# Running maxima of absolute values in a bit-linear FFN: VectorE takes every second pair of units itself

## The chip, the cores and the metric

One core of a Trainium2 chip runs the whole kernel. The metric is the device time of one execution in microseconds; a kernel's time is the median of its runs. Times inside an execution come from one profiled execution of the same program, in microseconds from the start of its span.

## What is computed

A Flamingo block: gated cross-attention with a learned temperature, then a gated FFN whose two linear layers are quantised. The change lies in the FFN. Cut to that:

```python
def act_quant(x):
    scale = 127.0 / clip(max(abs(x), axis=-1), 1e-05)      # one scale per token
    return clip(round(x * scale), -128, 127) / scale

h = bit_linear(layernorm(x), w1)          # (8, 100, 512) -> (8, 100, 2048)
h = depthwise_conv1d(h, conv_w, conv_b)   # 3 taps along the 100 tokens
h = silu(h)
x = x + tanh(g_ffn) * bit_linear(h, w2)   # act_quant(h) needs max |h| over 2048
```

The second layer can't start on a token before the largest absolute value among its 2048 hidden units is known.

## The kernel before

Five engines run their own instruction lists, written out by hand, and meet by semaphores; each engine takes its list strictly in order.

The FFN holds hidden units on partitions and tokens on the free dimension. The 8 sequences are cut in two halves of 4 (400 tokens), and the 2048 hidden units in 16 blocks of 128. So there are 32 units of work, numbered n (first half 0 to 15, second half 16 to 31), and 16 pairs k of units 2k and 2k+1. A tile of a pair is 128x800.

For each unit TensorE multiplies (`hidden`, line 855; 8 matmuls) into one of five banks. ScalarE takes the middle tap and the bias into a buffer `conv` (`centre`, six buffers), and for odd units also one neighbour's tap into `side` (`neighbour`). VectorE adds the other taps out of the bank (`add_neighbours`, line 1521): two passes for an even unit, one for an odd one, whose third tap GpSimd adds from `side` (the loop that ends at line 559). Then ScalarE does the SiLU of the pair into `g_act` (`silu`), one turn of its list later, and the absolute values of the pair into `g_size` (`sizes`), two turns later. VectorE takes the running maximum over pairs into `g_abs` (`larger`, line 1538), also two turns later, behind the odd unit's `add_neighbours`. A turn of ScalarE's list for pair k is: `centre(2k)`, `sizes(k-2)`, `centre(2k+1)`, `neighbour(2k+1)`, `silu(k-1)`.

After the last pair of a half, VectorE takes the larger of the two blocks of `g_abs` into `g_top` (line 1545). TensorE transposes it (`transpose_tops`: for the first half behind unit 21, for the second behind the seventh block of the second layer), VectorE makes the token scales, and TensorE spreads them over the partitions. VectorE then scales and rounds `g_act` to `g_q` (`round_hidden`), block by block, and TensorE multiplies `g_q` with the second layer's weights (`out_tile`, line 900). The last two calls of `larger` and the second `g_top` lie between the first rounding steps of the first half; behind them VectorE only rounds and writes outputs. `link` makes VectorE wait for the end of an instruction before the next one starts.

Of the kernel before, what the change touches and what calls it, by code (L numbers as in the profile page):

```python
# [10 lines left out]
ALU = mybir.AluOpType  # L11
# [9 lines left out]
def flamingo_block(  # L21
# [31 lines left out]
    FT = f_w1.shape[2] // P  # L53
# [11 lines left out]
    NH = HB * SQ  # L65
# [10 lines left out]
    with ExitStack() as ctx:  # L76
# [4 lines left out]
        def sem(name):  # L81
            return ctx.enter_context(nc.semaphore(name))
# [109 lines left out]
        def overlay(words, *tensors):  # L192

            over = ExitStack()
            if words:
                sb(over, f"room_{tensors[0][0]}", [P, words])
            made = [sb(over, *t) for t in tensors]
            over.close()
            return made
# [22 lines left out]
        g_act, g_size, conv, g_abs, side = overlay(  # L222
            0, ("g_act", [P, FT, NT]), ("g_size", [P, 2, 2, NH]), ("conv", [P, 6, NH]), ("g_abs", [P, 2, NH]), ("side", [P, 2, NH]))
# [22 lines left out]
        c1_done, silu_done, size_done = sem("c1_done"), sem("silu_done"), sem("size_done")  # L246
# [9 lines left out]
        tok_done, yt_lo_done, c3_done, g_abs_done = (sem(n) for n in ("tok_done", "yt_lo_done", "c3_done", "g_abs_done"))  # L256
# [20 lines left out]
        class Chain:  # L277
# [5 lines left out]
            def link(self, ins):  # L283
                self.n += 1
                ins.then_inc(self.sem, 1)
                self.eng.wait_ge(self.sem, self.n)
# [649 lines left out]
        def _(act):  # L936
# [293 lines left out]

            def sizes(k):

                act.wait_ge(silu_done, k + 1)
                if k >= 2:
                    act.wait_ge(g_abs_done, k - 1)
                half, f = divmod(2 * k, FT)
                nc.scalar.activation(g_size[:, k % 2], g_act[:, f : f + 2, NH * half : NH * (half + 1)],  # L1237
                                     ACT.Abs).then_inc(size_done, 1)

            for k in range(FT):  # L1240
                centre(2 * k)
                if k >= 2:
                    sizes(k - 2)
                centre(2 * k + 1)
                neighbour(2 * k + 1)
                if k:
                    silu(k - 1)
                if k == 1:
                    deviations(4, B - 1, B)
                    normalise(B - 1)  # L1250
                if k == 4:
                    tokens_high(B - 1)
            sizes(FT - 2)
            silu(FT - 1)
            sizes(FT - 1)

        @block.vector
        def _(dve):
            chain = Chain(dve, dve_step)
            link = chain.link  # L1260
# [276 lines left out]

            def larger(k):

                dve.wait_ge(size_done, k + 1)  # L1540
                t = g_size[:, k % 2]
                dve.tensor_tensor(g_abs[:], t if k % 8 == 0 else g_abs[:], t, ALU.max).then_inc(g_abs_done, 1)
                dve.wait_ge(g_abs_done, k + 1)
                if k % 8 == 7:
                    dve.tensor_tensor(g_top[k // 8][:], g_abs[:, 0], g_abs[:, 1], ALU.max).then_inc(top_done, 1)
# [28 lines left out]
            for n in range(2 * FT):  # L1574
                add_neighbours(n)
                if n % 2 and n >= 5:
                    larger((n - 5) // 2)
                if n == 0:
                    outputs_low(B - 1)
                if n == 2:  # L1580
                    residual(B - 1)
                if n == 3:
                    inverse_deviations(4, B - 1, B)
                if n == 4:
                    quantise(B - 1)
                if n == 9:
                    tokens_low(B - 1)
                if n == 22:
                    token_scales(0, HEAD_BANK)
            dve.wait_ge(h_ready, 2 * FT)  # L1590
            round_hidden(0, 0, 2, 3)
            larger(FT - 2)
            round_hidden(0, 2, 4, 3)
            larger(FT - 1)
            round_hidden(0, 4, 8, 3)
            token_scales(1, 6)
# [58 lines left out]
```

## Time and profile before

| | |
|---|---|
| median of 3 runs | 770.49 us (768.63 to 772.88) |
| profiled execution | 771.21 us, of which its span 768.1 us |
| FFN's 32 units, from the first conv on ScalarE to the first g_q | 658.6 to 723.5 us |
| first g_top ends | 701.0 us |
| second g_top ends | 729.7 us |
| last g_q ends | 760.8 us |

In the rows below times are us unless marked ns. PE is TensorE's matmul, PEld its weight load, DVE is VectorE, ACT ScalarE, POOL GpSimd. L12 is line 12 of the kernel. `out<-in` are the program's names. PEclk is the granted clock of TensorE as a share of full speed (1.00 is 2.4 GHz, 0.50 is 1.2 GHz). An engine's idle time costs nothing unless something on the path to the end waits for it.

### The profile page before, as it was taken

The numbers are of one execution on the slowest core, as the hardware profiler recorded it, in microseconds if no ns is written. First come the engines' busy times: TensorE is split into PE (matmuls) and PEld (weight loads), VectorE is DVE, ScalarE is ACT, GpSimd is POOL, SyncE is SP. The second block draws the span as 40 slices with busy tenths as digits, with TensorE's granted clock in tenths as the row PEclk, the third lists the DMA queues.
The fourth block names the chain that finished last, engine by engine and source line by source line (L and its number), as shares of the span: only waits on it lengthen the run. The fifth ranks groups of instructions, "written<-read, shape, count | busy, mean of one in ns | idle before, by whom it ended". The sixth has DMA issues, their size and how long they took to land.

```text
span 768.1 us, 13090 instructions
## 1 busy us (share of the span) xinstructions
PE 637.8 (83%) x4902; PEld 533.2 (69%) x4902; DVE 516.8 (67%) x1074; ACT 404.7 (53%) x718; POOL 350.9 (46%) x341
## 2 busy tenths in 40 slices
PE   0766946999899899889899989989964877987786
PEld 0766825888788788779779868878852656876642
DVE  6953369587387577667838747757754766388987
ACT  0234564566366456556536636645652568598700
POOL 9500125068148437616905823852575557233300
PEclk9978965999999999999999999999976885898899
DMA  9377961631621622343162161152536004000002
GB/s 249 128 254 195 263 205 56 203 117 34 225 78 41 209 97 70 113 146 118 33 226 96 51 228 61 59 167 99 198 80 204 28 1 137 1 1 0 1 19 67
DMA packets 51169, 87.57 MB, mean 114 GB/s; under 512 B 14942, under 2 KB 42718, under 8 KB 49058
## 3 DMA queue, kind: packets, MB, share of 16 engines
q1 hardware_dynamic: 43076, 73.02, 29.4%
q10 hardware_dynamic: 8030, 13.72, 5.6%
q8 instruction: 38, 0.62, 0.4%
q14 instruction: 25, 0.20, 0.1%
HBM read 41.35 MB, written 4.92 MB: 60 GB/s over the span
## 4 chain that ended last, share of the span: by engine, by line
PE 56%; DVE 17%; ACT 10%; DMA 6%; issue 4%; POOL 3%; SPq 1%; ACTq 1%; POOLq 0%; DVEq 0%
PE psum L568 33%; PE psum L669 8%; PE psum L654 6%; PE psum L686 5%; DMA w_seen<-in_f_w 3%; DMA k<-kl 3%; DVE neg_max L1279 2%; DVE g_act L1565 2%; PE psum L901 2%; POOL e_sum L448 2%; DVE e_stats L1285 1%; DVE g_q L1566 1%; ACT w_seen L965 1%; ACT e L1013 1%; ACT g_size L1237 1%
## 5 line engine op out<-in xcount | busy, mean ns | idle before, releaser
L448 POOL TENSOR_TENSOR e_sum<-e_sum,e 128x400 f32<-128x400 f32 (+1 forms) x128 | 134.3, 1049 | 64.9 <-ACT e L1025 58.7
L1279 DVE TENSOR_REDUCE neg_max<-psum 100x1 f32<-100x722 f32 x128 | 114.3, 893 | 69.3 <-PE psum L654 69.3
L1013 ACT ACTIVATE e<-psum,neg_max 100x722 f32<-100x722 f32 x128 | 110.2, 863 | 80.2 <-DVE neg_max L1279 79.5
L1285 DVE BATCH_NORM_STATS2 e_stats<-e 100x6 f32<-100x361 f32 x256 | 123.4, 525 | 8.9 <-ACT e L1013 8.8
L568 PE MATMUL psum<-ctx_lo,wk_hi 128*128 128x360 f32 (+1 forms) x256 | 90.9, 355 | 24.4 <-POOL ctx_lo L425 24.4
L448 POOL TENSOR_TENSOR e_sum<-e 128x400 f32<-128x400 f32 x32 | 34.0, 1062 | 162.5 <-ACT e L1025 147.0
L669 PEld LDWEIGHTS psum<-qs,k 128*128 128x128 f32 (+1 forms) x768 | 95.9, 190 | 12.6 <-ACT e L1025 11.5
L669 PE MATMUL psum<-qs,k 128*128 128x100 f32 (+1 forms) x768 | 95.0, 268 | 7.9 <-ACT e L1025 7.8
L654 PE MATMUL psum<-k,q 128*100 128x362 f32 (+1 forms) x256 | 74.1, 378 | 25.5 <-ACT e L1013 21.1
L1025 ACT ACTIVATE e<-psum 128x400 f32<-128x400 f32 x192 | 86.2, 502 | 13.3 <-PE psum L669 11.8
L568 PE MATMUL psum<-ctx_hi,wk_hi 128*128 128x360 f32 (+1 forms) x256 | 88.0, 344 | 0.0
L568 PE MATMUL psum<-ctx_hi,wk_lo 128*128 128x360 f32 (+1 forms) x256 | 87.9, 343 | 0.0
L1273 DVE SCALAR_TENSOR_TENSOR kl<-psum,bk_c,kh 128x362 fp32r<-128x362 f32 (+1 forms) x64 | 37.6, 592 | 69.1 <-ACT kh L978 69.1
L568 PE MATMUL psum<-wv_lo,ctx_hi 128*128 128x512 f32 (+1 forms) x192 | 77.0, 401 | 0.0
L568 PE MATMUL psum<-wv_hi,ctx_lo 128*128 128x512 f32 (+1 forms) x192 | 75.8, 395 | 0.0
L568 PE MATMUL psum<-wv_hi,ctx_hi 128*128 128x512 f32 (+1 forms) x192 | 75.6, 394 | 0.0
L978 ACT ACTIVATE kh<-psum,bk_c 128x362 fp32r<-128x362 f32 (+1 forms) x64 | 35.8, 560 | 65.4 <-PE psum L568 55.6
L654 PEld LDWEIGHTS psum<-k,q 128*100 128x100 f32 x256 | 36.9, 175 | 48.1 <-ACT e L1013 28.4
L568 PEld LDWEIGHTS psum<-ctx_lo,wk_hi 128*128 128x128 f32 x256 | 51.5, 201 | 26.7 <-POOL ctx_lo L425 24.4
L435 POOL TENSOR_TENSOR ctx_lo<-ctx_raw,ctx_hi 128x384 fp32r<-128x384 f32 (+1 forms) x56 | 54.0, 964 | 4.7
L686 PE MATMUL psum<-e,v_sb 128*32 128x100 f32 (+1 forms) x1536 | 55.0, 264 | 0.6 <-DVE heads_out L1342 0.6
L986 ACT COPY v_sb<-psum 128x512 f32<-128x512 f32 (+1 forms) x48 | 28.2, 587 | 49.4 <-PE psum L568 31.1
(177 smaller groups left out, 1216.9 us busy)
## 6 DMA issues: line engine op xcount, KB each, us to landing
k<-kh SPq DMA_DIRECT2D x64, 181.0 KB, 3.1
ctx_raw<-in_ctx_t SPq DMA_DIRECT2D x8, 1444.0 KB, 7.6
k<-kh SPq DMA_DIRECT2D x64, 180.0 KB, 3.5
w_seen<-in_f_w ACTq DMA_DIRECT2D x16, 512.0 KB, 4.5
k<-kl SPq DMA_DIRECT2D x32, 181.0 KB, 4.3
k<-kl SPq DMA_DIRECT2D x32, 180.0 KB, 4.0
q<-q_parts SPq DMA_DIRECT2D x24, 200.0 KB, 3.1
qs<-q_soft_hl ACTq DMA_DIRECT2D x24, 200.0 KB, 2.3
```

What stands on the lines that cost most here:

```text
L435: pool.tensor_tensor(ctx_lo[:, c, cols], ctx_raw[:, c, cols], f32(ctx_hi[:, c, cols]), ALU.subtract).then_inc(ctx_split, 1)
L448: pool.tensor_tensor(acc, e2[0:n, (v - 1) % NE, :] if kt == 1 else acc, e2[0:n, v % NE, :], ALU.add).then_inc(e2_added, 1)
L568: last = pe.matmul(o, a, b, start=n == 0, stop=n == 3 * C - 1)
L654: last = pe.matmul(psum[0:SQ, a + halves[n].start : a + halves[n].stop], q4[:, j, g, :], k4[:, k_slot(b, g), j, halves[n]], start=True, st ...
L669: last = pe.matmul(bank(4 + v % 2, p1=n, c0=SQ * j, c1=SQ * (j + 1)), k4[:, k_slot(i, g), j, P * kt : P * kt + n], qs4[:, j, g, :], start= ...
L686: last = pe.matmul(bank(HEAD_BANK, p0=DK * j, p1=DK * (j + 1), c0=2 * SQ * (g % 2), c1=2 * SQ * (g % 2) + SQ), v_sb[i % 2][0:n, kt, DK * h ...
L978: nc.scalar.activation(kh[:, s % 2, halves[n]], bank(k_bank(b, u), c1=w), ACT.Identity, bias=bk_c[:, g : g + 1], accum_out=k_sum[:, b % 2, ...
L1013: nc.scalar.activation(e1[:, h % 2, :], scores_of(h % 2), ACT.Exp, bias=neg_max[:, stat_col(h) : stat_col(h) + 1]).then_inc(e1_ready, 1)
L1025: nc.scalar.activation(e2[0:n, v % NE, :], bank(4 + v % 2, p1=n, c1=4 * SQ), ACT.Exp).then_inc(e2_ready, 1)
L1273: dve.scalar_tensor_tensor(out=kl[:, s % 2, halves[n]], in0=bank(k_bank(b, u), c1=w), scalar=bk_c[:, g : g + 1], in1=f32(kh[:, s % 2, halv ...
L1279: dve.tensor_reduce(neg_max[:, s : s + 1], scores_of(h % 2), AX.X, ALU.max, negate=True).then_inc(max_done, 1)
L1285: last = dve.bn_stats(e_stats[:, h, n, :], e1[:, h % 2, HALF * n : HALF * (n + 1)])
```

## The change

For odd pairs ScalarE no longer writes absolute values, and the count and the two buffers of `g_size` go by even pairs alone. For odd pairs VectorE works on `g_act` itself: a running maximum with the pair, and behind it, once that has ended, a second pass that multiplies the pair by -1 and takes the maximum again (one scalar_tensor_tensor). Even pairs stay as they were.

```diff
             def sizes(k):
 
+                if k % 2:
+                    return
                 act.wait_ge(silu_done, k + 1)
-                if k >= 2:
-                    act.wait_ge(g_abs_done, k - 1)
+                if k >= 4:
+                    act.wait_ge(g_abs_done, k - 3)
                 half, f = divmod(2 * k, FT)
-                nc.scalar.activation(g_size[:, k % 2], g_act[:, f : f + 2, NH * half : NH * (half + 1)],
+                nc.scalar.activation(g_size[:, k // 2 % 2], g_act[:, f : f + 2, NH * half : NH * (half + 1)],
                                      ACT.Abs).then_inc(size_done, 1)
...
             def larger(k):
 
-                dve.wait_ge(size_done, k + 1)
-                t = g_size[:, k % 2]
-                dve.tensor_tensor(g_abs[:], t if k % 8 == 0 else g_abs[:], t, ALU.max).then_inc(g_abs_done, 1)
+                if k % 2:
+                    half, f = divmod(2 * k, FT)
+                    g = g_act[:, f : f + 2, NH * half : NH * (half + 1)]
+                    dve.wait_ge(silu_done, k + 1)
+                    link(dve.tensor_tensor(g_abs[:], g_abs[:], g, ALU.max))
+                    dve.scalar_tensor_tensor(out=g_abs[:], in0=g, scalar=-1.0, in1=g_abs[:], op0=ALU.mult,
+                                             op1=ALU.max).then_inc(g_abs_done, 1)
+                else:
+                    dve.wait_ge(size_done, k // 2 + 1)
+                    t = g_size[:, k // 2 % 2]
+                    dve.tensor_tensor(g_abs[:], t if k % 8 == 0 else g_abs[:], t, ALU.max).then_inc(g_abs_done, 1)
                 dve.wait_ge(g_abs_done, k + 1)
```

## Rows read from the trace of the kernel before

**Rows 1.** The page's first part: busy time, share of the span and instructions.

```profile
PE 637.8 (83%) x4902; PEld 533.2 (69%) x4902; DVE 516.8 (67%) x1074; ACT 404.7 (53%) x718; POOL 350.9 (46%) x341
```

**Rows 2.** Busy time by stretches: PE, PEld, DVE, ACT, POOL (instructions), PEclk, DMA, GB/s.

```profile
680.00:690.00 10.00, 9.74 (x53) 9.17 (x52) 8.99 (x14) 10.00 (x18) 4.66 (x4) 1.00 0.01 2
```

**Rows 3.** The chain that ended last: start, length, engine, tile, line.

```profile
664.15 1.47 PE psum L862 x8
...
701.02 1.09 PE psum L871 x4
702.11 2.68 PE psum L862 x8
704.82 0.69 ACT conv L1213
...
724.65 5.95 PE psum L901 x16
730.63 2.83 PE psum L901 x12
733.46 0.45 PE psum L871 x4
```

**Rows 4.** ScalarE in order of time, one turn: start, duration, line, operation, tiles.

```profile
686.70 0.92 ACT L1237 ACTIVATE g_size<-g_act 128x800 f32<-128x800 f32 x1
687.46 0.74 ACT L1213 ACTIVATE conv<-psum,conv_c,taps 128x400 f32<-128x400 f32 x1
688.03 0.65 ACT L1220 ACTIVATE side<-psum,taps 128x400 f32<-128x400 f32 x1
688.51 0.94 ACT L1228 ACTIVATE g_act<-conv 128x800 f32<-128x800 f32 x1
689.27 0.75 ACT L1213 ACTIVATE conv<-psum,conv_c,taps 128x400 f32<-128x400 f32 x1
```

**Rows 5.** VectorE in order of time, one turn; in brackets idle time and its releaser.

```profile
685.63 0.63 DVE L1529 SCALAR_TENSOR_TENSOR conv<-psum,taps,conv 128x396 f32<-128x396 f32 x1 [0.21 <-ACT side L1220]
686.17 0.98 DVE L1542 TENSOR_TENSOR g_abs<-g_abs,g_size 128x800 f32<-128x800 f32 x1
687.19 0.63 DVE L1529 SCALAR_TENSOR_TENSOR conv<-psum,taps,conv 128x396 f32<-128x396 f32 x1
687.86 0.63 DVE L1535 SCALAR_TENSOR_TENSOR conv<-psum,taps,conv 128x396 f32<-128x396 f32 x1
688.78 0.63 DVE L1529 SCALAR_TENSOR_TENSOR conv<-psum,taps,conv 128x396 f32<-128x396 f32 x1 [0.30 <-ACT side L1220]
```

**Rows 6.** Groups from 640 us on: count, busy us, mean ns, idle before.

```profile
L1529 DVE SCALAR_TENSOR_TENSOR conv<-psum,taps,conv 128x396 f32<-128x396 f32 x32 | 20.1, 629 | 11.4 <-ACT conv L1213 6.6 <-ACT side L1220 4.4
...
L1566 DVE TENSOR_SCALAR g_q<-g_act 128x400 bf16<-128x400 f32 x32 | 11.8, 369 | 1.1
```

**Rows 7.** VectorE in order of time, at the first and the second g_top.

```profile
698.80 0.98 DVE L1542 TENSOR_TENSOR g_abs<-g_abs,g_size 128x800 f32<-128x800 f32 x1
699.82 1.15 DVE L1545 TENSOR_TENSOR g_top<-g_abs 128x400 f32<-128x400 f32 x1
...
729.11 0.57 DVE L1545 TENSOR_TENSOR g_top<-g_abs 128x400 f32<-128x400 f32 x1
```

**Rows 8.** GpSimd in order of time: second of its 16 convs, and pair 9's.

```profile
667.69 0.89 POOL L559 TENSOR_TENSOR conv<-conv,side 128x396 f32<-128x396 f32 x1 [5.03 <-DVE conv L1529]
...
699.03 1.50 POOL L559 TENSOR_TENSOR conv<-conv,side 128x396 f32<-128x396 f32 x1 [1.65 <-DVE conv L1529]
```

**Rows 9.** Waits, 676 to 703 us and 709 to 730: total us, times, longest.

```profile
DVE conv L1529 <- ACT side L1220: 2.1, 7, 0.4
...
DVE conv L1529 <- ACT side L1220: 1.4, 4, 0.5
```

**Rows 10.** Two stretches of TensorE alone: length, busy (matmuls), PEclk, DMA, GB/s.

```profile
605.00:610.00 5.00, 3.03 (x31) 1.00 0.01 3
...
702.00:704.00 2.00, 2.00 (x8) 0.50 0.00 0
```

## Prediction

> **What bounds the kernel now.** I read the page's busy shares first: TensorE is at 83%, VectorE 67%, ScalarE 53%, GpSimd 46% [rows 1]. None is full, so the shares alone price nothing. The change touches only the FFN's two projections, from about 659 us to the end, so the next view is the busy time by stretches there. Between 680 and 690 us ScalarE is busy for all of the 10 us, VectorE for 9.0 and GpSimd for 4.7 [rows 2]. ScalarE sets the pace of this loop and VectorE has a little room.
>
> The order in time of ScalarE's instructions shows one turn (one pair of units): from one start to the next, g_size takes 0.76 us, conv 0.57, side 0.48, g_act 0.76, and the turn's other conv 0.57 again: 3.14 us [rows 4]. The same view of VectorE shows its turn: conv (odd unit) 0.54, g_abs 1.02, conv 0.67, then the last conv, after which it idles 0.30 us until side is written: 3.15 us from odd unit to odd unit [rows 5]. So VectorE waits once a turn for ScalarE. The view of waits says how much: 2.1 us in 7 waits up to the first g_top, 1.4 us in 4 after it [rows 9].
>
> Last the chain of waits, to see that this loop reaches the end. The first g_top releases the transposes on TensorE; unit 22 behind them takes 2.68 us, and ScalarE starts on it at 704.82. In the tail TensorE starts its second projection on the first g_q, and the second transposes at 733.46 lead to the scales of the second half [rows 3]. From there VectorE's rounding runs nearly without gaps. So time lost on VectorE before either g_top reaches the end in full.
>
> **The change, part by part.** *Removed:* 8 of the 16 g_size passes on ScalarE, 0.76 us from start to start each [rows 4], together 6.1 us. Most of that buys only what VectorE can use: its waits. If ScalarE is never late again, VectorE gets back its idle 2.1 + 1.4 us, and in each of those 11 places another 0.09 us, since the next conv need not wait for the end of the one before: 0.63 us of duration [rows 6] against 0.54 from start to start where nothing is waited for [rows 5]. That is 2.73 us before the first g_top and 1.76 after it, 4.49 together. Is ScalarE really early enough? Two turns without one g_size are 6.29 - 0.76 = 5.5 us, and VectorE's two turns, as priced below, are longer, so yes. Nor does ScalarE's g_act, which waits for GpSimd's conv, hold VectorE: from the odd unit's conv, GpSimd ends after 0.8 + 1.5 us [rows 7, 8], then g_act 0.76 and the next conv 0.69: some 3.8 us, while VectorE comes to that unit only two thirds into its next turn, after 4.3 us even without an added pass.
>
> *Added:* 8 passes on VectorE (scalar_tensor_tensor, 128x800 f32, both inputs in SBUF), each behind a wait for the end of the running maximum. No row shows this pass. Below: the maximum on the same tiles, 0.98 us [rows 7]. Above: the scalar_tensor_tensor that is there, 0.629 us for 396 elements [rows 6], stretched by 404 more at the maximum's rate between 400 (0.57, rows 7) and 800 elements, which makes 1.05. I take 0.98, since that row has the same tiles, both inputs in SBUF and no scalar read from memory; with the 0.04 us that a dependent instruction follows later [rows 5], 1.02 us a pass. Queued behind each pass on VectorE are the next pair's convs, on which GpSimd's conv, the g_act and TensorE's unit five further on wait.
>
> *What the added pass meets.* GpSimd's conv of the pair is released by the odd unit's conv, so it runs just when VectorE works on g_abs. Without that company it takes 0.89 us, in the loop 1.50 [rows 8]. The reverse shows once: the first g_top is the second two-input SBUF pass in a row, started 0.04 us behind a maximum, with GpSimd's conv (699.03 to 700.53) still running; it takes 1.15 us. The second g_top, without GpSimd, takes 0.57 [rows 7]. The added pass stands in exactly the first one's place, behind a maximum, in 7 of its 8 occurrences (pairs 1, 3, 5, 7, 9, 11, 13). So I add 0.57 us of blocking to each of these: 1.59 us. The pass of pair 15 comes after GpSimd's last conv and costs 1.02. The block's bounds are 0 and 0.57, with one way beyond: in "SBUF — State Buffer", section "Who interferes with whom", the Trainium skill says that a VectorE instruction with two SBUF inputs and a GpSimd instruction that reads SBUF exclude each other, and the one that comes second waits for the whole of the first. By that the block could be GpSimd's whole 0.89, and the sum 7 x 0.32 = 2.2 us higher; the first g_top shows 0.57 instead, because GpSimd had begun before the maximum was over. And since the pass of pair 7 now takes the block, the first g_top sheds it: -0.57 us.
>
> *Sum.* To the first g_top: 4 x 1.59 - 0.57 - 2.73 = 3.06 us. TensorE's and ScalarE's steps behind it shift by the same amount, as they wait for it. After it: 3 x 1.59 + 1.02 - 1.76 = 4.03 us. Together +7.1 us. As a formula for what follows, with x a pass and b its block: 8x + 7b - 0.57 - 4.49.
>
> The other edits cost nothing: ScalarE's wait on g_abs reaches two pairs further back, and the odd pairs' wait on silu_done is for a g_act that ended a turn earlier. In the tail TensorE's fifth block of units follows directly on the fourth at 730.63 [rows 3]; it needs g_q(4), which pair 15's pass delays, so that 1.02 us isn't hidden there.
>
> The profiled execution took 771.21 us, 768.1 of it the span. The sum makes that 778.3. The median of the three runs is 0.72 us lower, so the forecast is 770.5 + 7.1 = **777.6 us**.
>
> **The rivals.**
> *No block.* GpSimd's conv waits for both VectorE passes, or the new pass doesn't exclude it. Then b = 0: 8 x 1.02 - 5.06 = +3.1 us, **773.6**. For it: g_act has half a microsecond or more to spare, so a later conv on GpSimd would cost nothing. Against it: the first g_top, blocked in the same place.
> *VectorE absorbs it (not slower).* Place: VectorE's turn between 677 and 723 us, where ScalarE is the full engine now. If a pass costs less than 5.06 / 8 = 0.63 us, everything fits into VectorE's waits and the kernel gets faster; up to 1.11 us, block included, the change stays within 0.5%. At the rate of the rounding, 0.369 us for 400 elements [rows 6], a pass would be 0.74 + 0.04 us and the time 770.5 + 8 x 0.78 - 5.06 = **771.7**. For it: ScalarE's relief is real. Against it: the rounding has one input tensor, and the maximum, with two, pays 0.98 [rows 7]. In "ScalarE: Activation LUTs", section "Rules for kernel authors", the Trainium skill sends max and mul to VectorE rather than ScalarE; here a g_size takes ScalarE 0.92 us [rows 4] and the nearest VectorE pass 0.98, so this trace doesn't bear that out for f32 with two inputs.
> *The clock falls too.* TensorE's turn needs two units of 1.47 us [rows 3], so in a turn of about 3.6 it idles more, in gaps of over a microsecond. After the 4.4 us in which it waited for the first g_top its granted clock was 0.50, the lower level [rows 10], and unit 22 took 2.68 us where an earlier unit took 1.47 [rows 3]. Once more inside the loop, over three units, this would cost 3 x 1.2 = 3.6 us: **781.2**. Against it: between 605 and 610 us the engine was busy 3.0 of 5 us and kept 1.00 [rows 10].
>
> **How the numbers follow.** Forecast 60%, no block 17%, absorbed 10%, lower clock 8%, something I don't see 5%. The forecast's own range is 775.5 to 780: -0.1 to +0.5 us from the pass, and some 2 us either way since the three runs of before lie between 768.63 and 772.88. For 8 in 10 the range must take in most of "no block" and reach the lower clock: **773.0 to 781.2**. Half a per cent, about what a measurement of this kernel can tell from no change, is 3.85 us, a limit of 774.3. Slower: 58 of the forecast's 60, the clock case, a third of "no block" and 2 of the unseen: 0.74. Same: the rest of "no block", "absorbed" and 2 of the forecast's: 0.23. Faster would need a pass of under 0.15 us, so only the unseen gives it: 0.03.
>
> **What the profile after should show.** Eight SCALAR_TENSOR_TENSOR on g_abs, seven of about 1.55 us and the last of 0.98; if all are near 1.0, "no block" was right, and then GpSimd's conv of the odd pairs must be near 2.5 us instead of 1.5. The first g_top at 0.57 instead of 1.15. VectorE's waits for side gone, ScalarE idle in the loop and waiting for VectorE or GpSimd. Two turns of VectorE at some 7.1 us instead of 6.3. The end of the first g_top 3 us later, the last g_q 7 us later, with TensorE's clock at 1.00 between 680 and 696 us. The forecast is wrong if VectorE still waits for ScalarE in the loop, or if the delay at the first g_top doesn't come through to the tail.

## Result and profile after

The changed kernel takes 777.66 us (median of 6 runs, 774.62 to 779.08), the kernel before 770.0 in the same comparison: 7.7 us more, a ratio of 1.009 with an interval of 1.006 to 1.0121. It is slower, by about 0.9%. The ratios below are also against the kernel before, run in the same comparison, with the interval in brackets.

Runs of one kernel differ by several microseconds, and most of that arises ahead of the FFN: in the profiled executions here the first g_abs starts anywhere between 671.7 and 681.5 us. Three executions of one kernel (the later scales, below) start it at 673.9, 678.0 and 681.5 us, and from there to the last g_q they take 81.43, 81.48 and 81.41. So traces are compared below by one stretch, from the start of the first g_abs to the end of the last g_q. Before it is 760.83 - 676.23 = 84.60 us; after it is 767.11 - 675.38 = 91.73, that is 7.13 more. Cut at the end of the first g_top it is 24.74 and 59.86 us before, 27.83 and 63.90 after.

VectorE in order of time, changed kernel, two turns (against [rows 5]), columns as there:

```profile
689.59 0.62 DVE L1531 SCALAR_TENSOR_TENSOR conv<-psum,taps,conv 128x396 f32<-128x396 f32 x1
690.13 0.98 DVE L1552 TENSOR_TENSOR g_abs<-g_abs,g_size 128x800 f32<-128x800 f32 x1
691.14 0.63 DVE L1531 SCALAR_TENSOR_TENSOR conv<-psum,taps,conv 128x396 f32<-128x396 f32 x1
691.81 0.63 DVE L1537 SCALAR_TENSOR_TENSOR conv<-psum,taps,conv 128x396 f32<-128x396 f32 x1
692.36 0.62 DVE L1531 SCALAR_TENSOR_TENSOR conv<-psum,taps,conv 128x396 f32<-128x396 f32 x1
692.89 0.98 DVE L1546 TENSOR_TENSOR g_abs<-g_abs,g_act 128x800 f32<-128x800 f32 x1
693.91 1.57 DVE L1547 SCALAR_TENSOR_TENSOR g_abs<-g_act,g_abs 128x800 f32<-128x800 f32 x1
695.51 0.63 DVE L1531 SCALAR_TENSOR_TENSOR conv<-psum,taps,conv 128x396 f32<-128x396 f32 x1
696.18 0.63 DVE L1537 SCALAR_TENSOR_TENSOR conv<-psum,taps,conv 128x396 f32<-128x396 f32 x1
696.72 0.62 DVE L1531 SCALAR_TENSOR_TENSOR conv<-psum,taps,conv 128x396 f32<-128x396 f32 x1
...
702.64 0.57 DVE L1555 TENSOR_TENSOR g_top<-g_abs 128x400 f32<-128x400 f32 x1
```

No bracket with idle time is left: in these turns VectorE doesn't wait, and two of them take 696.72 - 689.59 = 7.13 us where they took 6.3. The first g_top has lost its block: 0.57 us, where [rows 7] have 1.15.

The two instructions of the odd pairs on g_abs, changed kernel: count, then shortest, median and longest in ns, first and last start:

```profile
L1546 DVE TENSOR_TENSOR g_abs<-g_abs,g_act x8: 980/981/982, 678.1 to 733.4; 128x800 f32<-128x800 f32 x8
L1547 DVE SCALAR_TENSOR_TENSOR g_abs<-g_act,g_abs x8: 991/1566/1569, 679.2 to 734.4; 128x800 f32<-128x800 f32 x8
```

The added pass takes 1.57 us seven times and 0.99 us once, in the tail, where GpSimd has nothing left to do. GpSimd's conv beside the pass at 693.91 began before it and ended inside it, at 694.63:

```profile
693.12 1.51 POOL L559 TENSOR_TENSOR conv<-conv,side 128x396 f32<-128x396 f32 x1 [1.26 <-DVE conv L1531]
```

Waits of the changed kernel from 676 to 706 us (against [rows 9]): total us, times, longest:

```profile
ACT g_act L1228 <- POOL conv L559: 4.4, 3, 1.9
PEld psum L862 <- DVE conv L1537: 4.3, 4, 1.5
PE psum L862 <- DVE conv L1537: 2.9, 3, 1.2
```

The row "VectorE waits for side" is gone. ScalarE now waits for GpSimd, a row that the kernel before doesn't have there, and TensorE's waits for VectorE have grown: from 676 to 703 us of the kernel before they were 1.4 us for the weight loads and 0.3 for the matmuls. The pace has passed from ScalarE to VectorE. The busy time by stretches says the same (columns as in [rows 2]): VectorE up from 8.99 to 9.75, ScalarE down from 10.00, TensorE's granted clock unchanged at its upper level.

```profile
680.00:690.00 10.00, 8.08 (x41) 7.08 (x40) 9.75 (x14) 8.93 (x15) 3.01 (x2) 1.00 0.01 2
690.00:700.00 10.00, 7.56 (x40) 6.89 (x39) 9.75 (x14) 6.67 (x12) 4.51 (x3) 1.00 0.00 0
```

### The profile page after: what moved, and what is told of

The parts are those of the page before. It is cut to its first block, busy times and chain, and to the rows that moved or that the text cites. A ratio compares the mean times of both kernels' runs of the same rounds, so it can differ in the third digit from the quotient of the medians.

```text
span 774.4 us, 13082 instructions
## 1 busy us (share of the span) xinstructions
PE 637.8 (82%) x4902; PEld 533.2 (69%) x4902; DVE 527.0 (68%) x1082; ACT 399.1 (52%) x710; POOL 351.0 (45%) x341
## 4 chain that ended last, share of the span: by engine, by line
PE 57%; DVE 20%; ACT 8%; DMA 5%; issue 4%; POOL 4%; SPq 1%; ACTq 0%; POOLq 0%; DVEq 0%
PE psum L568 35%; PE psum L669 8%; PE psum L654 6%; PE psum L686 5%; DVE g_act L1575 2%; DVE neg_max L1281 2%; DMA k<-kl 2%; DMA w_seen<-in_f_w 2%; POOL e_sum L448 2%; DVE g_q L1576 1%; DVE conv L1531 1%; DVE e_stats L1287 1%; ACT e L1013 1%; DVE wk_hi L1266 1%; DVE g_abs L1547 1%
```

## Experiments

**Is the 0.57 us a wait for GpSimd?** Two ways to take it away. The first moves five of the passes (`negative` is the added pass) to where GpSimd is done:

```diff
                     link(dve.tensor_tensor(g_abs[:], g_abs[:], g, ALU.max))
-                    dve.scalar_tensor_tensor(out=g_abs[:], in0=g, scalar=-1.0, in1=g_abs[:], op0=ALU.mult,
-                                             op1=ALU.max).then_inc(g_abs_done, 1)
+                    if k in LATE:
+                        return
+                    negative(k)
...
                 add_neighbours(n)
+                if n % 2 == 0 and (n - 6) // 2 in LATE:
+                    negative((n - 6) // 2)
```

> The second passes of pairs 1, 3, 5, 9 and 11 stand behind the next even unit's two convs instead of right behind the maximum; nothing else changes. My theory (a pass costs 1.02 us, and 0.57 us more where GpSimd's conv is still running): the five moved passes last about 1.0 us instead of 1.57, the stretch from the first g_abs to the end of the last g_q falls from 91.7 us by 5 x 0.57 = 2.9 to 88.9, and the time from 777.7 to 774.8. Rival (the pass itself costs 1.57 in the loop, wherever it stands): 91.7 and 777.7.

Measured: 774.75 us, ratio 1.0065 (1.0032 to 1.0098). VectorE in order of time, this kernel, around a moved pass (L1545):

```profile
679.25 0.98 DVE L1556 TENSOR_TENSOR g_abs<-g_abs,g_act 128x800 f32<-128x800 f32 x1
680.26 0.63 DVE L1531 SCALAR_TENSOR_TENSOR conv<-psum,taps,conv 128x396 f32<-128x396 f32 x1
680.93 0.63 DVE L1537 SCALAR_TENSOR_TENSOR conv<-psum,taps,conv 128x396 f32<-128x396 f32 x1
681.47 0.98 DVE L1545 SCALAR_TENSOR_TENSOR g_abs<-g_act,g_abs 128x800 f32<-128x800 f32 x1
```

Two instructions later the same pass takes 0.98 us. The stretch is 765.13 - 676.48 = 88.65 us, 3.08 less than in the changed kernel where 2.9 were expected.

The second leaves the pass where it is and shortens GpSimd's work to one sequence of four, so it leaves the third tap out for the others:

```diff
-                pool.tensor_tensor(c[:, :, 0 : SQ - 1], c[:, :, 0 : SQ - 1], t[:, :, 1:SQ], ALU.add).then_inc(c3_done, 1)
+                pool.tensor_tensor(c[:, 0:1, 0 : SQ - 1], c[:, 0:1, 0 : SQ - 1], t[:, 0:1, 1:SQ], ALU.add).then_inc(c3_done, 1)
```

> GpSimd's conv is done for one sequence of four, so the third tap of the odd units is left out for the other three; all else as in the changed kernel. My theory (the second pass waits for GpSimd's running conv): that conv, freed by the end of the maximum, is over almost at once, the seven long passes fall from 1.57 to about 1.0 us, the stretch from 91.7 to 87.7 us, the time to 773.7. Rival (the 0.57 us are a cost of two dependent passes in a row, whoever else is running): passes of 1.57 and 777.7.

Measured: 773.17 us, ratio 1.0048 (1.0021 to 1.0076). The passes of this kernel, columns as above, and GpSimd's conv in the same form:

```profile
L1547 DVE SCALAR_TENSOR_TENSOR g_abs<-g_act,g_abs x8: 993/1032/1036, 680.0 to 731.4; 128x800 f32<-128x800 f32 x8
```

```profile
L559 POOL TENSOR_TENSOR conv<-conv,side x16: 359/972/976, 661.8 to 724.0; 128x99 f32<-128x99 f32 x16
```

The pass falls to 1.03 us in its old place, the stretch to 764.12 - 676.26 = 87.86. GpSimd's conv, 0.36 us when alone, still shows 0.97, 0.61 more; it starts while the maximum runs, so I read that as its own wait for the maximum. Both kernels say the same, and a fixed price of two dependent passes in a row is out. So is the pass being slow by itself.

**What is ScalarE's relief worth?** Once without the passes, which leaves the negative values of the odd pairs out of the maxima:

```diff
-                    link(dve.tensor_tensor(g_abs[:], g_abs[:], g, ALU.max))
-                    dve.scalar_tensor_tensor(out=g_abs[:], in0=g, scalar=-1.0, in1=g_abs[:], op0=ALU.mult,
-                                             op1=ALU.max).then_inc(g_abs_done, 1)
+                    dve.tensor_tensor(g_abs[:], g_abs[:], g, ALU.max).then_inc(g_abs_done, 1)
```

> The second pass is left out for all odd pairs, so their negative values are not counted in the maxima; ScalarE still does only the even pairs' absolute values. My theory (without the passes only VectorE's waits are gained back, 4.49 us, and the first g_top is blocked again): the stretch from the first g_abs to the end of the last g_q falls below the 84.6 us of before by 4.5 to 80.1, the time is 765.5; if TensorE then waits so little for the first g_top that its clock stays up, 1 to 2 us less. Rival (the loop is held by GpSimd's conv, g_act or TensorE's units, so that VectorE keeps waiting): at most half of that, 82.4 and 767.8 or more. Second rival (ScalarE's 6.1 us come back in full): 763.9.

Measured: 768.07 us, ratio 0.9961 (0.9937 to 0.9984). The stretch is 761.54 - 680.06 = 81.48, 3.12 us less than before: neither my 4.5, nor the rival's 2.2 or less, nor the 6.1 of the second rival. Waits of this kernel from 705 to 730 us:

```profile
ACT conv L1213 <- PE psum L862: 5.9, 5, 2.8
...
DVE conv L1531 <- ACT conv L1213: 1.9, 1, 1.9
...
DVE conv L1531 <- ACT side L1220: 0.8, 2, 0.5
```

Up to the end of the first g_top 2.31 us came back (22.43 us against 24.74), nearly the 2.73 I had counted. Behind it only 0.81 of 1.76: there ScalarE waits 5.9 us for TensorE, which restarts after the transposes (4.4 in the kernel before), VectorE's gap behind the first g_top is still 1.9 us, and it still waits for side behind that. So VectorE's waits in the second half aren't all ScalarE's doing.

Once with the passes, but with all of ScalarE's work back:

```diff
-                dve.tensor_tensor(g_abs[:], t if k % 8 == 0 else g_abs[:], t, ALU.max).then_inc(g_abs_done, 1)
+                if k % 2:
+                    half, f = divmod(2 * k, FT)
+                    g = g_act[:, f : f + 2, NH * half : NH * (half + 1)]
+                    link(dve.tensor_tensor(g_abs[:], g_abs[:], t, ALU.max))
+                    dve.scalar_tensor_tensor(out=g_abs[:], in0=g, scalar=-1.0, in1=g_abs[:], op0=ALU.mult,
+                                             op1=ALU.max).then_inc(g_abs_done, 1)
+                else:
+                    dve.tensor_tensor(g_abs[:], t if k % 8 == 0 else g_abs[:], t, ALU.max).then_inc(g_abs_done, 1)
```

> ScalarE keeps all 16 absolute values and VectorE uses them, and VectorE does the second pass on odd pairs on top; the result is the same. My theory (with the passes VectorE sets the pace and the removed work on ScalarE bought nothing beyond the very first turns): as the changed kernel within 0.8 us, 91.7 to 92.5 us from the first g_abs to the last g_q, 777.7 to 778.5. Rival (the relief of ScalarE paid for part of the passes): up to 4.5 us slower than the changed kernel, 782.

Measured: 776.54 us, ratio 1.0091 (1.006 to 1.0122), where the changed kernel has 1.009. The stretch is 773.71 - 681.51 = 92.20 us, 0.47 more than in the changed kernel. Waits of this kernel from 682 to 740 us:

```profile
ACT g_act L1228 <- POOL conv L559: 3.9, 5, 1.1
...
DVE conv L1529 <- ACT conv L1213: 2.0, 1, 2.0
...
DVE conv L1529 <- ACT side L1220: 0.4, 1, 0.4
```

VectorE's wait for side comes once, 0.4 us, in the first turn; the 2.0 us are the gap behind the first g_top, which all of these kernels have. Eight passes of 0.76 us, given up on ScalarE, buy half a microsecond once VectorE sets the pace.

**Does the pass in the tail count in full?** Pair 15 goes back to ScalarE, the other odd pairs stay:

```diff
-                if k % 2:
+                if k % 2 and k < 15:
                     return
...
-                nc.scalar.activation(g_size[:, k // 2 % 2], g_act[:, f : f + 2, NH * half : NH * (half + 1)],
+                nc.scalar.activation(g_size[:, (k + 1) // 2 % 2], g_act[:, f : f + 2, NH * half : NH * (half + 1)],
...
-                if k % 2:
+                if k % 2 and k < 15:
                     half, f = divmod(2 * k, FT)
...
-                    dve.wait_ge(size_done, k // 2 + 1)
-                    t = g_size[:, k // 2 % 2]
+                    dve.wait_ge(size_done, (k + 1) // 2 + 1)
+                    t = g_size[:, (k + 1) // 2 % 2]
```

> The changed kernel, with pair 15's absolute values back on ScalarE, so that VectorE has one pass less in the tail, between the first rounding steps. My theory (a pass in the tail lies on the path in full, and ScalarE is idle there): from the end of pair 13's second pass to the end of the last g_q 1.0 us less than the changed kernel's 38.3 us, so 37.3, and 776.6 in time, which a few runs can hardly tell. Rival (TensorE's second projection sets the tail's pace and hides the pass): 38.3 as before.

Measured: 776.72 us, ratio 1.0085 (1.0055 to 1.0114). From the end of pair 13's pass to the end of the last g_q it takes 765.05 - 727.39 = 37.66 us, against 38.31 in the changed kernel: 0.65 less, not 1.0. VectorE reaches the second g_top 1.02 us sooner (5.62 us behind that pass instead of 6.64), and 0.37 is lost behind it. The chain of this kernel:

```profile
728.55 9.05 PE psum L901 x28
737.60 0.45 PE psum L871 x4
738.05 0.02 issue
738.07 0.70 DVE g_max L1561
```

TensorE's first 28 matmuls of the second projection run as one piece of 9.05 us: it has become the later one, and VectorE waits 0.95 us for the transposes instead of 0.71. In the kernel before, these 28 matmuls were also one piece, of 8.81 us (724.65 to 733.46 in [rows 3]), after a wait of 4.7 us for the first g_q; here that wait was 7.7. TensorE's granted clock after its idle time was at the lower level here until about 734 us. So the theory holds for two thirds of the pass and the rival for the rest.

**A version that beats both.** The trace of before had a gap of 2.0 us on VectorE behind the first g_top, where TensorE had waited 4.4 us and restarted at the lower clock [rows 10]. Waits of the kernel before from 697 to 735 us, and VectorE's first row behind the gap:

```profile
ACT conv L1213 <- PE psum L862: 4.4, 3, 2.8
PE psum L871 <- DVE g_top L1545: 4.4, 1, 4.4
...
PE psum L877 <- DVE diag L1555: 0.7, 1, 0.7
```

```profile
705.60 0.63 DVE L1529 SCALAR_TENSOR_TENSOR conv<-psum,taps,conv 128x396 f32<-128x396 f32 x1 [2.00 <-ACT conv L1213]
```

First the transposes, the token scales and their spreading were all moved on by two units:

```diff
-                if n == 21:
+                if n == 23:
                     transpose_tops(0, HEAD_BANK)
-                if n == 24:
+                if n == 26:
                     spread_scales(0, 3)
...
-                if n == 22:
+                if n == 24:
                     token_scales(0, HEAD_BANK)
```

> The kernel before, with the first transposes on TensorE behind unit 23 instead of unit 21, VectorE's first token scales behind unit 24's convs and the spreading behind unit 26. The absolute values stay on ScalarE. My theory (TensorE's 4.4 us wait for the first g_top, and the lower clock after it, cost VectorE its 2.0 us gap there and keep ScalarE waiting 4.4 us for units 22, 23 and 25): the gap goes, VectorE's time from the first g_abs to the last g_q falls from 84.6 us to about 81.3, the time by 3.3 us against the kernel before. Rival (TensorE then waits for the scales, or the second half is held by VectorE's 2.4 us of token scales anyway): 1 us or less.

Measured: 769.99 us, ratio 1.0001 (0.9976 to 1.0026); the stretch is 759.32 - 674.55 = 84.77. No gain. Waits of this kernel from 697 to 735 us, and two stretches (all engines):

```profile
PE psum L877 <- DVE diag L1555: 3.5, 1, 3.5
...
PE psum L871 <- DVE g_top L1545: 1.3, 1, 1.3
```

```profile
700.00:702.00 2.00, 2.00 (x12) 1.99 (x12) 1.97 (x4) 2.00 (x4) 0.84 (x1) 1.00 0.00 0
...
708.00:712.00 4.00, 4.00 (x10) 3.32 (x11) 3.02 (x5) 0.11 (x1) 1.50 (x1) 0.50 0.00 0
```

The wait had moved from the transposes to the scales, and with it the lower clock. The same kernel with pair 1 alone as in the change, its pass moved as in the first experiment:

```diff
+            GIVEN = (1,)
...
+                if k in GIVEN:
+                    dve.wait_ge(silu_done, k + 1)
+                    link(dve.tensor_tensor(g_abs[:], g_abs[:], pair_act(k), ALU.max))
+                    return
...
+                if n % 2 == 0 and (n - 6) // 2 in GIVEN:
+                    negative((n - 6) // 2)
```

> As the one with the transposes two units later, and of the change only pair 1: its absolute values are given up on ScalarE, and VectorE's second pass stands behind the next even unit's convs, where GpSimd is done. My theory (one pass of 1.02 us fits in the VectorE waits of the six turns that follow, some 0.38 us each, and ScalarE gains 0.76 us): 0.5 to 0.8 us below the kernel with later transposes. Rival (every pass costs, as in the changed kernel): 0.3 to 1 us above it.

Measured: 768.83 us, ratio 0.9991 (0.9966 to 1.0015), which can't be told from the kernel before. In the trace the end of the first g_top comes 24.07 us after the first g_abs, not 24.73. The rest is 0.68 us shorter as well; why was not followed.

Then the spreading was moved behind unit 30:

```diff
-                if n == 26:
+                if n == 30:
                     spread_scales(0, 3)
```

> The kernel before with the first transposes behind unit 23, VectorE's first token scales behind unit 24's convs and the spreading behind unit 30. My theory (in the kernel with the spreading behind unit 26 TensorE's wait had only moved: 1.3 us for the first g_top, but 3.5 us for the scales, with the lower clock behind it; behind unit 30 the scales are long there): VectorE's 2.0 us gap and its later waits go, and the stretch from the first g_abs to the end of the last g_q falls from 84.6 us to 81.0, the time by 3.6 us against the kernel before. Rival (the second half is held by ScalarE's turns, or by yet another wait of TensorE): 83.5 us or more, 1 us or less.

Measured: 766.22 us, ratio 0.9929 (0.9901 to 0.9957): faster than the kernel before. The stretch is 762.94 - 681.53 = 81.41 us, where 81.0 were expected. It was run again for one profile,

> The kernel before with the later token_scales again, for a second profile of it. By either theory: about 766 us, and 81.4 us (81 to 82) from the start of the first g_abs to the end of the last g_q.

which took 769.66 us in its one execution, no less than the kernel before (769.15), though its stretch is 759.46 - 677.98 = 81.48 us; so it was measured once more:

> The later token_scales for a third time, now in more rounds, since one execution of it took no less time than the kernel before. My theory: the 3.1 to 3.2 us by which the stretch from the first g_abs to the last g_q is shorter are saved for good, so the ratio is about 0.996 and its interval lies below 1. Rival: what is saved there is lost again, or lies within the scatter; then the interval holds 1.

Measured: 766.19 us, ratio 0.9954 (0.9929 to 0.9979), the size that the stretch gives: 755.32 - 673.89 = 81.43 us, 3.17 less than before. Waits of this last execution from 697 to 735 us, and the stretch behind the first g_top:

```profile
PE psum L871 <- DVE g_top L1545: 1.3, 1, 1.3
...
DVE conv L1529 <- ACT side L1220: 0.3, 1, 0.3
```

```profile
700.00:704.00 4.00, 4.00 (x24) 3.99 (x23) 3.93 (x6) 4.00 (x7) 2.23 (x2) 1.00 0.00 0
```

TensorE still waits 1.3 us for g_top but no longer for the scales, its clock stays at the upper level, the 2.0 us gap on VectorE is gone, and VectorE waits for side once, 0.3 us, after the first g_top, where it waited 1.4 before [rows 9]. That gap and 1.1 us of waits for side make up nearly all of the 3.17 us; how much of it TensorE's wait cost and how much its lower clock was not separated. And with pair 1 given up on ScalarE:

> The same, and of the change only pair 1, with its second pass behind the next even unit's convs. My theory (up to the first g_top one pass fits in VectorE's waits, as it did with the spreading behind unit 26): up to the end of the first g_top 24.1 us instead of 24.7, and the stretch to the last g_q 0.6 us shorter than without it, 80.4 us. Rival: no shorter than without it.

Measured: 766.79 us, ratio 0.9957 (0.9927 to 0.9987). VectorE around the pass in this kernel, and its first wait for side:

```profile
674.41 0.98 DVE L1563 TENSOR_TENSOR g_abs<-g_abs,g_act 128x800 f32<-128x800 f32 x1
...
676.64 0.98 DVE L1555 SCALAR_TENSOR_TENSOR g_abs<-g_act,g_abs 128x800 f32<-128x800 f32 x1
...
686.72 0.63 DVE L1536 SCALAR_TENSOR_TENSOR conv<-psum,taps,conv 128x396 f32<-128x396 f32 x1 [0.19 <-ACT side L1220]
```

In the trace the stretch is 752.47 - 671.65 = 80.82, 0.59 less than the 81.41 without it in the same comparison, and the first g_top ends after 24.11 us: one pass does fit in VectorE's waits. The times of the two kernels can't tell 0.6 us.

**Do VectorE's own waits set the price?** In the kernel with the later scales VectorE has fewer waits to give back behind the first g_top. The change was put on top of it: the changed kernel with the three constants above, 23, 24 and 30.

```diff
-                if n == 21:
+                if n == 23:
...
-                if n == 24:
+                if n == 30:
...
-                if n == 22:
+                if n == 24:
```

> The change on top of the later token_scales. My theory: the change's price is the work that VectorE gets minus the waits of VectorE's own that this work fills. With the later scales VectorE hardly waits after the first g_top (two late converts, 0.19 + 0.37 us, against 1.76 us in the kernel before), so the change costs more than there: 3.1 us in the first part and 3 x 1.6 + 1.0 - 0.6 = 5.2 in the rest, 8.3 together. The stretch from the first g_abs to the last g_q goes from 81.4 to 89.7 us, and the time from 766.2 to about 774.5 us. Rival: the change costs its 7.1 us of the stretch whatever waits VectorE has; then the stretch is 88.5 and the time about 773.3 us.

Measured: a stretch of 767.15 - 677.04 = 90.11 us, 8.68 more than without the change (81.43) where 8.3 and the rival's 7.1 were expected. Up to the end of the first g_top it is 27.86 us against 24.73, 3.13 more, as in the kernel before. From there to the first rounding step (the first `g_act<-g_act,psum`) it is 23.66 against 19.46, 4.20 more: 3 x 1.59 us of passes less the 0.56 us of waits that the expectation had them fill. Behind that it is 38.59 against 37.24, 1.35 more where 1.02 was expected. VectorE's wait for TensorE before its first output, without the change and with it, accounts for 0.28 of the difference; why TensorE came later there was not followed:

```profile
738.49 0.75 DVE L1571 SCALAR_TENSOR_TENSOR x<-psum,g_out,x 100x512 f32<-100x512 f32 x1 [0.51 <-PE psum L901]
```

```profile
750.30 0.75 DVE L1581 SCALAR_TENSOR_TENSOR x<-psum,g_out,x 100x512 f32<-100x512 f32 x1 [0.79 <-PE psum L901]
```

Waits of this kernel from 703 to 740 us:

```profile
ACT g_act L1228 <- POOL conv L559: 8.3, 4, 3.8
```

ScalarE has up to 3.8 us to spare at a time here, and no wait for side is left on VectorE. The time is 778.37 us, ratio 1.0119 (1.0077 to 1.0161), 12.2 above the 766.2 without the change; the stretch accounts for 8.7 of these. The profiled execution, 777.78 us, is 8.1 above the one of the same comparison without the change (769.66), so I take the rest for scatter, which was not followed.

## Why the prediction came out as it did

*The bound.* That ScalarE set the loop's pace and that lost VectorE time before either g_top reaches the end held: the stretch grew by 3.09 us up to the first g_top (forecast 3.06) and by 4.04 after it (4.03). The time grew by 7.7 us, forecast 7.1. That the sum fits so closely is partly luck, since two of its steps did not hold as they stood.

*The pass and its block.* 0.98 us was taken for the pass; it is 0.99 (the upper bound of 1.05 is 1.04 by its own rows, 0.629 + 0.41). 0.57 was taken for the block from the first g_top; 1.566 - 0.991 = 0.575 was measured, with seven passes blocked and one not. Two experiments show its cause. The pass pays beside a conv of 128x396 on GpSimd (1.57 us) and hardly beside one of 128x99 (1.03 us), and what it pays is less than the 0.89 us of GpSimd's whole instruction, which had begun before. The rule that the prediction names from the Trainium skill's "SBUF — State Buffer", section "Who interferes with whom", agrees in who excludes whom. The whole 0.89 us, which the prediction gave as its price by that rule, would have made the sum 2.2 us too high; the measured 0.575 decides.

*ScalarE's relief: the step that failed.* "If ScalarE is never late again, VectorE gets back its idle time" put the 4.49 us down to the 8 removed g_size passes. The 4.49 us did come back, but the added passes took them: with ScalarE's work all kept they came back but for 0.47, and without the passes the relief alone gave 3.12. VectorE's own two turns had grown to 7.13 us, longer than ScalarE's 6.29 with all of g_size. What held is the other half of that step, that VectorE's added work counts less its own waits: with fewer waits to fill, behind the later scales, the same change cost 4.20 us between the first g_top and the first rounding step instead of 3.07, and 8.68 us of the whole stretch instead of 7.13 (0.3 of that is TensorE's in the tail). The error doesn't show in this forecast and would in the rivals: the formula's low end, and so the price of "VectorE absorbs it", was some 1.4 us too fast. 0.95 of that arises after the first g_top, where ScalarE itself waits for TensorE; the 0.42 before it was not followed.

*The tail.* From the end of pair 13's g_abs to the last g_q the time grew from 37.34 us to 38.31, by 0.97 where "that 1.02 us isn't hidden there" said 1.02. But only 0.65 went when the pass was taken away. The other 0.32 us stayed without it: TensorE had waited 7.7 us for the first g_q instead of 4.7 and took 9.05 us for its 28 matmuls instead of 8.81, and VectorE then waited longer for it, by 0.24 us for the transposes and by 0.09 for the first output. The prediction has no term for that; here too the sum fits by luck.

*The rivals.* "No block" falls with the seven passes of 1.57 us, and with GpSimd's conv, which stayed at 1.50. "VectorE absorbs it" falls with the same passes: with the block, 1.59 us a time from start to start, against a limit of 0.63. "The clock falls too" did not happen in the loop: 1.00 from 680 to 700 us, though TensorE waited up to 1.2 us at a time for VectorE.

## What to carry to other kernels

Before work is moved from a full engine to one with a little room, take the second engine's own turn with the new instruction in it: here 2.78 us of work in a turn of 3.15 left room for one pass of 1.0 us in about three turns, not in two. Price the moved instruction where it will stand, beside what runs at that time: the same pass cost 1.57 us right behind a maximum and 0.98 two instructions later. And an engine that waits once at a planned point can cost as much as the fuller engine does in the whole loop: here TensorE's wait for the first g_top and the lower clock behind it were worth 3.2 us, but only once both of its waits were moved, where ScalarE's relief without the passes was worth 3.1.

## What the runs showed that I had not expected

Moving a wait can leave the time where it was: with the transposes and the scales two units later TensorE waited 1.3 us there and 3.5 us for the scales, in place of 4.4 and 0.7, its granted clock fell to 0.50 all the same, and the stretch stayed at 84.8 us (84.6 before).

GpSimd's conv shows 1.50 us behind a maximum with 396 columns and 0.97 with 99, where alone it takes 0.89 and 0.36: 0.61 us more in both. So a duration in the trace can hold a wait. And giving up a g_size on ScalarE can buy nothing but a longer wait for ScalarE: behind the first g_top of the changed kernel ScalarE waited 1.30 us for unit 23 instead of 0.39, mostly because the g_size between its two convs there (0.76 us) was gone, and VectorE's gap stayed at 2.00 us.
